# The q product of a pre-norm attention block in plain float32 instead of three float32r passes

### What is the reference?

```python
# x: [4, 2048, 512]; 16 heads of 32; latent 128; M = 64, INNER = 16
n = layernorm(x)
q = n @ Wq + bq                        # the product that the change touches
kv = (n @ Wdown + bdown) @ Wup + bup   # k and v per head
q, k = rope(q), rope(k)                # by position
att = softmax(einsum('bthd,btgd->bthg', q, k) / sqrt(32))
x = x + einsum('bthg,btgd->bthd', att, v).reshape(B, T, D) @ Wout + bout
s = layernorm(x) @ Win + bin_
h = relu(s[..., None] * W1 + b1)
x = x + (einsum('btmh,mh->btm', h, W2) + b2) @ Wout2 + bout2
```

### What does the change do?

The q product reads xT and Wq as plain float32: four matmuls of 512 columns per tile, eight per block, where there were twelve per tile in three passes. Wq is loaded into a tile of its own and is not split, so a cast of ScalarE and a subtraction of VectorE over 128 x 2048 numbers go away at the start. The latent product still needs the high and low parts of xT. ScalarE therefore copies each half of xT from PSUM to a float32 tile, waits for that copy, and casts the high part from it; VectorE's subtraction is as before.

```diff
-        wq = [sb(f"wq_{n}", [P, KC, D], F32R) for n in ("hi", "lo")]
+        wq = sb("wq", [P, KC, D])
...
+        xT_full = sb("xT_full", [P, KC, TOK])
...
-            weight_in(2, wq_raw, Wq.rearrange("(c p) n -> p c n", p=P))
+            weight_in(2, wq[:, :, :], Wq.rearrange("(c p) n -> p c n", p=P))
...
+            def copy_xT(b):
+
+                for i in range(2):
+                    full = xT_full[:, 2 * i:2 * i + 2].rearrange("p c t -> p (c t)")
+                    wait_half(act, xT_done, b, i)
+                    nc.scalar.copy(full, ps[:, BANK_XT + i, :]).then_inc(xT_copied, 1)
+                    wait_half(act, xT_copied, b, i)
+                    nc.scalar.copy(xT[HI][:, 2 * i:2 * i + 2].rearrange("p c t -> p (c t)"), full).then_inc(xT_hi, 1)
...
-                    copy_hi(s + 1, xT_done, xT[HI], xT_hi, BANK_XT)
+                    copy_xT(s + 1)
...
-            weights_high(W_V, W_Q)
...
-            weights_low(W_V, W_Q)
...
             def q_product(b, t):
 
-                weights(b, W_Q)
+                if isinstance(b, int) and b == 0:
+                    pe.wait_ge(weights_in[2], 16)
+                wait_block(pe, xT_copied, 2, b)
                 if live(b - 1):
                     wait_half(s_centered, b - 1, t)
-                tok = slice(P * t, P * t + P)
-                for n, (a, w) in enumerate(PASSES):
-                    for c in range(KC):
-                        last = nc.tensor.matmul(ps[:, BANK_S + t, :], xT[a][:, c, tok], wq[w][:, c, :],
-                                                start=(n + c == 0), stop=(n == 2 and c == KC - 1))
+                for c in range(KC):
+                    last = nc.tensor.matmul(ps[:, BANK_S + t, :], xT_full[:, c, P * t:P * t + P], wq[:, c, :],
+                                            start=(c == 0), stop=(c == KC - 1))
                 last.then_inc(q_done, 1)
```

More of the change, by code:

```diff
@@ L146, in preln_block @@
         out_tok = [sb(f"out_tok{i}", [P, TILES, D]) for i in range(2)]
-        wq_raw = h_ffn[:, :, :].rearrange("p i t -> p (i t)").rearrange("p (c n) -> p c n", c=KC)
         wo_raw = [half[:, :, :, :, :].rearrange("p q c t d -> p (q c t d)").rearrange("p (c n) -> p c n", c=2)
@@ L202, in preln_block @@
         xT_hi = sem("xT_hi")
+        xT_copied = sem("xT_copied")
         xT_split = sem("xT_split")
@@ L430, in weight_parts @@
             return [(wd[part][:, :, :], wd_raw[:, :, :]), (wk[part][:, :, :], wu_raw[:, :, 0, :]),
-                    (wv[part][:, :, :], wu_raw[:, :, 1, :]), (wq[part][:, :, :], wq_raw[:, :, :]),
+                    (wv[part][:, :, :], wu_raw[:, :, 1, :]),
                     (wo[part][:, 0:2, :], wo_raw[0]), (wo[part][:, 2:4, :], wo_raw[1]),
@@ L434, in weight_parts @@
                     (w2o[part][:, :], w2_raw[:, :])]
-        WEIGHT_OF = (0, 1, 1, 2, 3, 3, 4, 5)
-        W_D, W_K, W_V, W_Q, W_O, W_I, W_2 = 1, 2, 3, 4, 6, 7, 8
+        WEIGHT_OF = (0, 1, 1, 3, 3, 4, 5)
+        W_D, W_K, W_V, W_O, W_I, W_2 = 1, 2, 3, 5, 6, 7
         @block.gpsimd
@@ L727, in first_step @@
                 ln1_apply(1, 1)
-                copy_hi(1, xT_done, xT[HI], xT_hi, BANK_XT)
+                copy_xT(1)
                 act.wait_ge(diag_zeroed, 2)
@@ L749, in step @@
                 if at(s, 1):
-                    weights_high(W_Q, W_2)
+                    weights_high(W_V, W_2)
                 if at(s, 3):
@@ L812, in _ @@
             ln1_of_first_block()
-            copy_hi(0, xT_done, xT[HI], xT_hi, BANK_XT)
-            weights_high(W_V, W_Q)
+            copy_xT(0)
             run_steps(act, first_step, step, TAIL)
@@ L974, in step_one @@
                 split_lo(2, xT_hi, xT[HI], xT[LO], xT_split, BANK_XT)
-                weights_low(W_Q, W_O)
+                weights_low(W_V, W_O)
             def step(s, par):
```

### What did one profiled run look like?

One profiled execution on the slowest core, in us unless ns is written; L12 is line 12 of the kernel. 1 busy time (PEld: TensorE's weight loads), 2 busy tenths in 40 slices (PEclk: granted clock), 3 DMA queues, 4 the chain that ended last, 5 costly groups with the idle time before them and its releaser, 6 DMA issues.

```text
span 847.0 us, 26414 instructions
## 1 busy us (share of the span) xinstructions
PE 809.3 (96%) x10504; PEld 682.8 (81%) x10504; DVE 684.2 (81%) x1026; ACT 545.2 (64%) x1142; POOL 617.7 (73%) x587
## 2 busy tenths in 40 slices
PE   3889999999999999999999999999999999999795
PEld 3667888888888888888888888888888888888674
DVE  5788888888788888788888878888878888887856
ACT  5556666677666667667666766666776666675343
POOL 4688787777778777778777777877777887776831
PEclk9999999999999999999999999999999999999999
DMA  8444443444443454453345444335444334534401
GB/s 239 136 139 135 129 132 114 149 157 139 152 130 118 111 161 140 151 154 110 113 138 160 135 152 134 113 110 161 143 148 155 114 116 129 161 112 130 136 14 75
DMA packets 58597, 113.16 MB, mean 134 GB/s; under 512 B 15936, under 2 KB 32320, under 8 KB 58560
## 3 DMA queue, kind: packets, MB, share of 16 engines
q1 hardware_dynamic: 58064, 111.86, 43.4%
q10 hardware_dynamic: 496, 0.79, 0.4%
HBM read 54.41 MB, written 33.03 MB: 103 GB/s over the span
## 4 chain that ended last, share of the span: by engine, by line
PE 89%; DVE 5%; POOL 2%; ACT 1%; DMA 1%; issue 1%; SPq 0%; ACTq 0%; DVEq 0%; POOLq 0%
PE ps L1253 20%; PE ps L1190 20%; PE ps L1233 10%; PE ps L1219 7%; PE ps L1266 7%; PE ps L1135 7%; PE ps L1201 5%; PE ps L1173 5%; PE ps L1159 5%; PE ps L1280 4%; DMA x_tok<-in_L_attn_x_dram 1%; DVE k_col L835 0%; DVE v_col L835 0%; DVE h_ffn L1043 0%; POOL v_col L466 0%
## 5 line engine op out<-in xcount | busy, mean ns | idle before, releaser
L674 ACT ACTIVATE h_ffn<-s_ffn,b_col,w_col 128x256 f32<-128x256 f32 x244 | 126.7, 590 | 4.8 <-issue 2.1
L511 POOL TENSOR_TENSOR prob<-prob,p_rsum 128x512 f32<-128x512 f32 x64 | 66.6, 1061 | 84.8 <-DVE p_rsum L892 84.8
L717 ACT ACTIVATE g_parts<-ps,b_col 64x128 fp32r<-64x128 f32 x62 | 22.5, 362 | 140.4 <-PE ps L1219 139.7
L520 POOL TENSOR_TENSOR oT_lo<-o_heads,oT_hi 128x512 fp32r<-128x512 f32 x60 | 76.6, 1300 | 42.2 <-ACT oT_hi L622 42.2
L835 DVE STREAM_TRANSPOSE k_col<-ps 128x512 f32<-128x512 f32 x64 | 64.0, 1078 | 24.3 <-PE ps L1233 24.3
L466 POOL TENSOR_TENSOR q_col<-q_col,bq_col 128x1024 f32<-128x1024 f32 x32 | 77.2, 2413 | 5.4 <-DVE q_col L835 5.4
L466 POOL TENSOR_TENSOR k_col<-k_col,bk_col 128x1024 f32<-128x1024 f32 x32 | 77.5, 2421 | 0.6 <-DVE k_col L835 0.6
L466 POOL TENSOR_TENSOR v_col<-v_col,bv_col 128x1024 f32<-128x1024 f32 x32 | 77.1, 2409 | 0.4 <-DVE v_col L835 0.4
L529 POOL TENSOR_TENSOR x_res<-x_res,bo_row 128x1024 f32<-128x1024 f32 x32 | 76.9, 2402 | 0.0
L537 POOL TENSOR_TENSOR x1b<-x,bo_row 128x1024 f32<-128x1024 f32 x31 | 74.0, 2388 | 0.0
L1190 PE MATMUL ps<-wq_hi,xT_hi 128*128 128x512 f32 x256 | 72.0, 403 | 0.1
(11 more groups left out here) (155 smaller groups left out, 2131.8 us busy)
## 6 DMA issues: line engine op xcount, KB each, us to landing
x_tok<-in_L_attn_x_dram SPq DMA_DIRECT2D x32, 512.0 KB, 4.3
x_res<-in_L_attn_x_dram SPq DMA_DIRECT2D x32, 512.0 KB, 5.0
k_diag<-k_col SPq DMA_DIRECT2D x126, 128.0 KB, 2.4
o_dram<-o_quad SPq DMA_DIRECT2D x31, 512.0 KB, 2.7
o_heads<-o_dram SPq DMA_DIRECT2D x124, 128.0 KB, 3.0
out_dram<-out_tok SPq DMA_DIRECT2D x31, 512.0 KB, 3.4
p_diag<-pT SPq DMA_DIRECT2D x248, 32.0 KB, 1.9
h_ffn<-in_L_attn_Wq_dram SPq DMA_DIRECT2D x1, 1024.0 KB, 9.3
```

The costliest lines, as they stand in the source:

```text
L511: nc.gpsimd.tensor_tensor(prob[:, t], prob[:, t], p_rsum[:, t, :].unsqueeze(2).to_broadcast([P, QUAD * R, H]), ALU.mult).then_inc(p_ready, 1)
L520: nc.gpsimd.tensor_tensor(of_tile(oT[LO], t), o_heads[:, :, :, t, :], of_tile(oT[HI], t).bitcast(F32), ALU.subtract).then_inc(oT_split, 1)
L674: last = nc.scalar.activation(h_sb[:, n, :], s_sb[:, :], ACT.Relu, bias=b1_col[:, n:n + 1], scale=w1_col[:, n:n + 1])
```

### How fast was the old version?

| | before |
|---|---|
| measured time, median | 850.04 us |
| the profiled execution's own time | 848.84 us |
| its span | 847.0 us |
| TensorE busy, share of span | 809.3 us, 96% |
| VectorE busy | 684.2 us, 81% |
| ScalarE busy | 545.2 us, 64% |
| GpSimd busy | 617.7 us, 73% |
| share of TensorE in the chain that ended last | 89% |
| share of the q product's line (L1190) in that chain | 20% |

### What was expected?

The prediction took TensorE to bound the kernel and summed 850 + 51 (float32 q product) + 12 (waits from ScalarE's longer copies) = 913 us, with a range of 894 to 926 us.

### Did it help?

Change in run time: +6.3%.

The changed kernel takes 903.56 us (median of two runs, 902.73 to 904.38) against 850.04 us: a ratio of 1.063 (95% interval 1.0584 to 1.0675), 53.5 us slower. The profiled execution took 904.38 us, its span is 902.6 us.

What follows compares the result with a forecast made beforehand.

Steps and rivals of the forecast that it cites:

- TensorE bounds the step, so what q costs there reaches the end: Whole kernel: TensorE is busy for 96% of the span and holds 89% of the chain, so q's cost moves the end.
- A float32 product of 512 columns costs about four float32r matmuls, 0.89 us, so eight cost 7.1 us: q product on TensorE: eight full-tile products replace 5.5 us a block, adding 1.6 us a block, 51 us over 32 blocks.
- The upper bound of the estimate: q product on TensorE: a full float32 product of 512 columns costs at most 0.94 us.
- the lower bound of 0.86 us: q product on TensorE: a full float32 product of 512 columns costs at least 0.86 us.
- The rival, that products on half-width tiles do not overlap and a full one costs 0.46 us: q product: eight cost 3.7 us, 1.8 us a block comes off, ending near 795 us; faster by over 2%: chance 0.05.
- ScalarE's longer way to xT uses up 1.0 us of slack, and TensorE waits 0.4 us a step: Layer-norm output before its transposes: four copies for two, about 1.3 us longer; 12 us of waiting over some 30 steps.
- VectorE's split of xT still ends ahead of the latent product: Split of xT before the latent product: it still ends ahead of that product; no time was added for it.
- At the start the missing Wq split saves what the longer copies cost: Kernel start: the saving and the cost about cancel, so no time was added.
- the price: q product on TensorE in plain float32: 1.6 us more a block, 51 us over 32 blocks.
- the stall: Transposes waiting for the late layer-norm output: around 0.4 us per step, 12 us over some 30 steps.

### Why was the prediction right in its direction and range, and which steps missed?

The forecast was 913 us, 894 to 926; 903.56 us came out. **The main cause is TensorE's price for plain float32.** With the q product in plain float32 and none of the extra copies, the kernel took 895.20 us, 45 us more than before, and TensorE's step grew by 1.38 us.

- *TensorE bounds the step, so what q costs there reaches the end.* Right. Leaving out one of four float32 products per tile took the step from 26.37 to 24.64 us, 0.87 us for each of the two products, which is what the array spends on one.
- *A float32 product of 512 columns costs about four float32r matmuls, 0.89 us, so eight cost 7.1 us.* Right in mechanism, a little large. The trace has 3.43 us for four products, 0.857 us each; by the step it is 6.88 us a block (24 x 0.229 = 5.50, plus 1.38). Predicted were 1.6 us more a block and 51 us in all; it was 1.38, 44 us over 32 blocks. The upper bound of the estimate was scaled up from products of 128 columns: 4 x 0.235 = 0.94. That is too much if such a product has a fixed share, which one of 512 columns pays once and not four times; no run shows that share by itself. Where the lower bound of 0.86 us, at which the measurement lies, comes from is not said. The Trainium skill, page "FP8 and Floating Point Precision", section "TensorE Precision Notes", has true float32 as four passes through the array. The trace agrees roughly: 0.857 us is 3.7 times the 0.229 us of a one-pass float32r matmul of the same size.
- *The rival, that products on half-width tiles do not overlap and a full one costs 0.46 us.* It falls with the 0.857 us.
- *ScalarE's longer way to xT uses up 1.0 us of slack, and TensorE waits 0.4 us a step.* Right in mechanism; the size was 0.30 us, 8 us over 28 steps in place of 12. The forecast's own terms, 1.3 us of longer copies less 1.0 us of slack, give 0.3 us; the 0.4 does not follow from them. With the copies alone in the old kernel the step grew from 25.00 to 25.30 us. In the changed kernel, with the square sums behind the copies cut short so that the layer-norm output came in time, the step fell from 26.69 to 26.36 us, though the copies stayed.
- *VectorE's split of xT still ends ahead of the latent product.* Right in a steady step: it ends at 451.63, the latent product starts at 453.02. At the start it does not: there TensorE waited 2.38 and 1.36 us for the split ahead of the first two latent products, and 1.49 and 0.17 us in the kernel before. With float32 and two plain casts it waited 1.49 and 0.17 us again, so the longer copies cost this.
- *At the start the missing Wq split saves what the longer copies cost.* Wrong as a forecast of the start. The first hidden sums come 8.7 us later, of which four blocks' q products explain 5.5 (4 x 1.38). The other 3.2 us were not foreseen. A saving by the missing split does not show: TensorE waited 1.13 us ahead of the first k product with the split as without it.

The sum from the spans: 8.7 us at the start, 47.4 us over 28 steps (28 x 1.69), -0.5 us at the end: 55.6 us, against 902.6 - 847.0; the medians lie 53.5 us apart. The forecast had 63. It put the price 7 us too high and the stall 4 us, while 3 us were missing at the start: the errors offset each other in part, and that is luck.

The rows of the start show one large part of the delay. These are the k product of block 0 and what follows it, in the changed kernel and then in the kernel before:

```profile
18.37 0.76 PE L1242 MATMUL ps<-wk_hi,lat_hi 128*128 128x512 f32 x1 [1.13 <-issue]
18.93 0.63 PE L1242 MATMUL ps<-wk_lo,lat_hi 128*128 128x512 f32 x1
...
21.07 8.42 PE L1199 MATMUL ps<-wq,xT_full 128*128 128x512 f32 x16
29.32 1.04 PE L1143 MATMUL ps<-ident,xn 128*128 128x128 f32 x8
```

```profile
18.07 0.47 PE L1233 MATMUL ps<-wk_hi,lat_hi 128*128 128x512 f32 x1 [1.13 <-DVE wq_lo L843]
18.38 0.39 PE L1233 MATMUL ps<-wk_lo,lat_hi 128*128 128x512 f32 x1
...
19.53 1.07 PE L1190 MATMUL ps<-wq_hi,xT_hi 128*128 128x512 f32 x4
```

The k product took 2.70 us in place of 1.46, and the q product behind it 8.25 us where eight float32 products take 6.86 in a steady step: 2.6 us in all. The matmuls of that k product stood 0.43 us apart in place of 0.23. The granted clock of 18 to 21 us reads 1.00 in the changed kernel all the same; from 41 to 44 us, where it reads 0.50, the lower of its two levels, they stand 0.43 us apart as well.

This slower pace is not shown to be the change's doing. The kernel with float32 alone took 2.70 us for that k product too, and the one that leaves out a quarter of the float32 products took 1.47 us, though TensorE's work is the same in the two up to there. Why the pace rose earlier in one than in the other stays open. It also means that the parts need not add at the start: the copies alone moved the first hidden sums by 8.0 us, and the float32 product alone by 9.4. By the transposes behind the second q product the changed kernel was 8.6 us late (51.07 against 42.52), 2.8 of it the price of two blocks; waits that then fell away took back part of the rest.

### What carries over to other kernels?

Ahead of any gain from fewer instructions, price a float32 matmul in the array's time from a row of the same kernel: here q cost more as eight plain products than as 24 float32r ones, 6.88 us a block against 5.50. Where such a row comes from narrow tiles that share the array, count a group that runs side by side as one product before scaling it to a full tile: a group of two or of four took 0.235 us for 128 columns, and a full product of 512 columns 0.857 us. And when work is added to an engine with idle time, look for the next output in its fixed order that the bottleneck reads, and take that output's slack off the bill: here 1.3 us of added copies cost 0.3 us a step, and shortening the square sums between them and that output, from 1.42 us to 0.78, removed it.

### What did the runs show of the hardware that was not expected?

A plain float32 product cost the array a little less than four float32r matmuls of its size: 0.857 us for 512 columns against 4 x 0.229 = 0.916 us. Why is not shown. At the start of the kernel the pace of the matmuls said more than the granted clock: float32r matmuls stood 0.43 us apart in a stretch where it reads 1.00, as in one where it reads 0.50, and 0.23 us apart in the steady steps.

And a stall can be partly hidden in TensorE's busy time. With only the longer copies put into the old kernel, its matmuls were busy for 99.49 us of a stretch of 100 us, so 0.5% shows as idle, though 0.30 us of each step of 25.30, 1.2%, were lost. The rest does not show in the matmul rows; the row of the weight loads showed 0.28 us of waiting for the layer-norm output.
